# Graph attention and expert network on one core: the order of work on the sync, scalar and tensor engines

### What is the reference?

```python
# graph layer, on layernorm(x)
h = einsum('nf,fhd->nhd', x, W)
e = leaky_relu(a_src[src] + a_dst[dst], 0.2)
alpha = softmax of e over the edges of each dst node
x = x0 + relu(segment_sum(h[src] * alpha, dst) + bias)
# expert layer, on layernorm(x), 256 -> 512 -> 256, float32
topk_vals, topk_idx = top_k(x @ gate_w + gate_b, 2)
moe = sum over the two experts of softmax(topk_vals) * (relu(x @ w1[e] + b1[e]) @ w2[e] + b2[e])
x = x + layernorm(y + moe) * gamma + beta      # y: the layernormed input of this layer
```

### What does the change do?

In the loop over blocks, TensorE transposes the rows of a burst's first pair before the sums of its block, and ScalarE copies them to `xT` before the block's exponentials (both stood behind the block's sums). ScalarE runs the burst's two `rectify` with the second `turn` in between, and the block's standard deviation behind that turn (`deviation`, formerly ahead of the burst); the copy and store of the second pair (`drain`) move behind the exponentials of the next block. The sync engine loads a burst's rows ahead of the weights of its first up matmuls. At the end, the gate, places and lengths of block 48 stand ahead of the burst of that block on TensorE, and the blanking of the queues' tails ahead of that burst's second weights. In the last bursts two joins are served after each burst instead of one after each pair.

```diff
--- before.py
+++ after.py
@@ -838,18 +838,16 @@
             at = 4 * m + 2 * h + i if isinstance(m, int) else eng.snap(m * 4 + (2 * h + i), min_val=0, max_val=LIST - 1)
             return eng.value_load(lists[0:1, half, bass.ds(at, 1)], min_val=0, max_val=high)
 
-        def last_bursts(eng, body, between=lambda m, h: None):
+        def last_bursts(eng, body, between=lambda m: None):
 
             n = eng.value_load(bursts[0:1, 0:1], min_val=(LEAST_LAST + 3) // 4, max_val=LIST // 4)
             least = (LEAST_LAST + 3) // 4
             u0 = DONE_PAIRS // 2
             for m in range(least):
-                for h in range(2):
-                    body(u0 + m, m, h)
-                    between(m, h)
+                body(u0 + m, m)
+                between(m)
             with eng.Fori(least, n) as m:
-                for h in range(2):
-                    body(m + u0, m, h)
+                body(m + u0, m)
 
         block = ctx.enter_context(nc.Block())
 
@@ -905,11 +903,11 @@
                 nc.sync.sem_inc(sp_went, 1)
                 for i in range(2):
                     load_w1(1, i, e[1][i])
+                load_rows(u, part, at)
                 sp.wait_ge(pair_done, u * 2 + 1)
                 nc.sync.sem_inc(sp_went, 1)
                 for i in range(2):
                     load_w1(0, i, e[0][i])
-                load_rows(u, part, at)
 
             def load_second(u, at):
 
@@ -945,15 +943,15 @@
 
             def feed(b, p, k):
                 q = 1 - p
+
+                def second(u):
+                    load_second(u, lambda lists, h, i, high: listed(sp, lists, u, h, i, high))
+
+                once(sp, b, FIRST_BURST + 1, second)
                 if not (isinstance(b, int) and b == 0):
                     store_xy(b - 1, q)
                     if not (isinstance(b, int) and b == NB - 1):
                         load_record(b + 1, q)
-
-                def second(u):
-                    load_second(u, lambda lists, h, i, high: listed(sp, lists, u, h, i, high))
-
-                once(sp, b, FIRST_BURST + 1, second)
                 if p == 1 and not isinstance(b, int):
                     with sp.If((k & (PS // 2 - 1)) < 1):
                         part = sp.snap(((b >> 3) + 7) & 7).with_bounds(min_val=0, max_val=PARTS - 2)
@@ -977,24 +975,22 @@
 
             store_xy(NB - 1, 0)
             u = NB - 1 - FIRST_BURST
+            blank_tails(PARTS - 1, (PARTS - 1) & 1)
             load_second(u, lambda lists, h, i, high: listed(sp, lists, u, h, i, high))
-            blank_tails(PARTS - 1, (PARTS - 1) & 1)
-
-            def last(u, m, h):
+
+            def last(u, m):
                 def at(lists, h, i, high):
                     return listed_last(sp, lists, m, h, i, high)
 
-                if h == 0:
-                    load_first(u, PARTS - 1, at)
-                else:
-                    load_second(u, at)
+                load_first(u, PARTS - 1, at)
+                load_second(u, at)
 
             joins = iter(range(LAST_JOIN + 1, PS * (PARTS - 1) + 1))
 
-            def between(m, h):
-                t = next(joins, None)
-                if t is not None:
-                    load_xy(t, t % 2)
+            def between(m):
+                for t in (next(joins, None), next(joins, None)):
+                    if t is not None:
+                        load_xy(t, t % 2)
 
             last_bursts(sp, last, between)
             for t in joins:
@@ -1447,17 +1443,29 @@
                 for i in range(2):
                     nc.scalar.dma_start(queue_out[bass.ds(row + (2 * h + i) * P, P), :], rows_out[:, h, i, :]).then_inc(out_stored[h], 16)
 
-            def pair(u, h, part, at, row):
-                n = u * 2 + h
-                if h == 0:
-                    turn(n)
-                e = [at(owner, h, i, X - 1) for i in range(2)]
-                rectify(n, 0, e[0])
-                rectify(n, 1, e[1])
-                if h == 0:
-                    turn(n + 1)
-                move_out(n, u, h)
-                store(n, h, part, row)
+            def out_row(u):
+                if isinstance(u, int):
+                    return u % (2 * PS) * (4 * P)
+                return act.snap((u & (2 * PS - 1)) * (4 * P), min_val=0, max_val=(2 * PS - 1) * 4 * P)
+
+            def burst(u, part, at, row, between=lambda: None):
+
+                n = u * 2
+                act.wait_ge(lists_ready, part + 1)
+                e = [[at(owner, h, i, X - 1) for i in range(2)] for h in range(2)]
+                for i in range(2):
+                    rectify(n, i, e[0][i])
+                turn(n + 1)
+                between()
+                move_out(n, u, 0)
+                store(n, 0, part, row)
+                for i in range(2):
+                    rectify(n + 1, i, e[1][i])
+
+            def drain(u, part, row):
+
+                move_out(u * 2 + 1, u, 1)
+                store(u * 2 + 1, 1, part, row)
 
             def spread(t, q):
                 act.wait_ge(mean_ready_j, t + 1)
@@ -1470,6 +1478,7 @@
             def exps(b, p, k):
                 if not (isinstance(b, int) and b == 0):
                     gate(b - 1)
+                once(act, b, FIRST_BURST, lambda u: turn(u * 2))
                 windows, windows_before = windows_for(act, slots_of(act, b)), windows_before_of(act, b)
                 with nc.scalar.Fori(0, windows) as w:
                     seen = act.snap(w + windows_before)
@@ -1479,38 +1488,43 @@
                     if not (isinstance(b, int) and b == 0):
                         with nc.scalar.If(w < 1):
                             gate_exp(b - 1)
-                act.wait_ge(mean_ready, (b + 1) * 2)
-                nc.scalar.activation(square[:], xy_out[:, p, 0:D], ACT.Square, bias=neg_mean[:, 0:1],
-                                     accum_out=sq_sum[:]).then_inc(squared, 1)
-                act.wait_ge(squared, b + 1)
-                nc.scalar.activation(std[:], sq_sum[:], ACT.Sqrt, bias=eps[:, 0:1], scale=1.0 / D).then_inc(std_ready, 1)
-                once(act, b, FIRST_JOIN + 1, lambda t: spread(t, 1 - p))
-
-                def out_row(u):
-                    if isinstance(u, int):
-                        return u % (2 * PS) * (4 * P)
-                    return act.snap((u & (2 * PS - 1)) * (4 * P), min_val=0, max_val=(2 * PS - 1) * 4 * P)
-
-                def burst(u):
-                    act.wait_ge(lists_ready, part_of(u) + 1)
-                    for h in range(2):
-                        pair(u, h, part_of(u), lambda lists, h, i, high: listed(act, lists, u, h, i, high), out_row(u))
-
-                once(act, b, FIRST_BURST, burst)
+
+                def deviation():
+                    act.wait_ge(mean_ready, (b + 1) * 2)
+                    nc.scalar.activation(square[:], xy_out[:, p, 0:D], ACT.Square, bias=neg_mean[:, 0:1],
+                                         accum_out=sq_sum[:]).then_inc(squared, 1)
+                    act.wait_ge(squared, b + 1)
+                    nc.scalar.activation(std[:], sq_sum[:], ACT.Sqrt, bias=eps[:, 0:1], scale=1.0 / D).then_inc(std_ready, 1)
+                    once(act, b, FIRST_JOIN + 1, lambda t: spread(t, 1 - p))
+
+                once(act, b, FIRST_BURST + 1, lambda u: drain(u, part_of(u), out_row(u)))
+                if isinstance(b, int):
+                    deviation()
+                else:
+                    with act.If(b < FIRST_BURST):
+                        deviation()
+                    once(act, b, FIRST_BURST, lambda u: burst(u, part_of(u), lambda lists, h, i, high: listed(act, lists, u, h, i, high),
+                                                              out_row(u), deviation))
 
             alternating(nc.scalar, NB, exps)
             gate(NB - 1)
             gate_exp(NB - 1)
+            u = NB - 1 - FIRST_BURST
+            burst(u, part_of(u), lambda lists, h, i, high: listed(act, lists, u, h, i, high), out_row(u))
+            drain(u, part_of(u), out_row(u))
             act.wait_ge(lists_ready, PARTS)
             spreads = iter(range(LAST_JOIN, PS * (PARTS - 1)))
 
-            def last(u, m, h):
-                pair(u, h, PARTS - 1, lambda lists, h, i, high: listed_last(act, lists, m, h, i, high), m * (4 * P) + STEPS * P)
-
-            def between(m, h):
-                t = next(spreads, None)
-                if t is not None:
-                    spread(t, t % 2)
+            def last(u, m):
+                row = m * (4 * P) + STEPS * P
+                turn(u * 2)
+                burst(u, PARTS - 1, lambda lists, h, i, high: listed_last(act, lists, m, h, i, high), row)
+                drain(u, PARTS - 1, row)
+
+            def between(m):
+                for t in (next(spreads, None), next(spreads, None)):
+                    if t is not None:
+                        spread(t, t % 2)
 
             last_bursts(act, last, between)
             for t in spreads:
@@ -1559,8 +1573,6 @@
 
```

(25 more changed lines are left out.)

### What does the profiler show before the change?

One profiled execution on the slowest core, in us unless ns is written; L12 is line 12 of the kernel. 1 busy time (PEld: TensorE's weight loads), 2 busy tenths in 40 slices (PEclk: granted clock), 3 DMA queues, 4 the chain that ended last, 5 costly groups with the idle time before them and its releaser, 6 DMA issues.

```text
span 3306.8 us, 51558 instructions
## 1 busy us (share of the span) xinstructions
PE 2020.8 (61%) x7811; PEld 1306.0 (39%) x7812; DVE 1433.0 (43%) x4204; ACT 619.8 (19%) x1660; POOL 1986.3 (60%) x2112
## 2 busy tenths in 40 slices
PE   2740534443677777777777777777776777764561
PEld 1530211111444444444444454545454544543451
DVE  8720535354534444444454444444444444441113
ACT  1300010101122222222222222222122222221221
POOL 2357777777776676667666766576656655520203
PEclk9855766766788888888888888888888888876776
DMA  5434443434766566656566756575656756543552
GB/s 164 162 108 146 109 116 106 116 106 122 233 188 214 181 220 201 221 183 225 185 206 215 227 178 214 181 238 186 200 185 201 247 175 207 183 146 119 201 173 83
DMA packets 360277, 584.49 MB, mean 177 GB/s; under 512 B 56679, under 2 KB 235081, under 8 KB 359846
## 3 DMA queue, kind: packets, MB, share of 16 engines
q0 software_dynamic: 97680, 274.02, 27.9%
q1 hardware_dynamic: 235700, 282.96, 26.0%
q10 hardware_dynamic: 26496, 24.13, 2.1%
HBM read 493.79 MB, written 88.79 MB: 176 GB/s over the span
## 4 chain that ended last, share of the span: by engine, by line
PE 43%; issue 15%; POOL 9%; DVE 7%; ACTq 6%; ACT 6%; DMA 2%; SPq 2%; POOLq 1%; DVEq 1%; PEldq 0%
PE bank L1598 21%; PE bank L1581 10%; PE bank L1569 9%; POOL arena L1078 9%; PE bank L1578 3%; ACTq L1448 2%; ACTq L833 2%; ACT rows_out L1440 2%; DVE arena L1351 1%; ACTq L798 1%; DMA rows_in<-queue_in 1%; PE bank L1557 1%; ACT xT L1427 1%; ACT hT L1433 1%; ACT square L1483 1%
## 5 line engine op out<-in xcount | busy, mean ns | idle before, releaser
L1078 POOL DMA_INDIRECT arena<-table,nbr x1643 | 1577.6, 960 | 619.5 <-issue 614.1
L1598 PE MATMUL bank<-arena,ident 128*128 (+1 forms) x1712 | 872.2, 674 | 535.6 <-DVE arena L1351 535.6
L1598 PEld LDWEIGHTS bank<-arena,ident 128*128 128x128 f32 x1712 | 368.3, 219 | 1003.9 <-DVE arena L1351 540.5
L1351 DVE TENSOR_TENSOR arena<-arena,bank x428 | 488.9, 1214 | 17.4 <-issue 17.3
L1569 PE MATMUL bank<-xT,w_turn 128*128 128x128 f32 x1472 | 271.9, 370 | 194.4 <-ACT xT L1427 194.4
L1569 PEld LDWEIGHTS bank<-xT,w_turn 128*128 128x128 f32 x1472 | 263.4, 282 | 206.9 <-issue 195.5
L1433 ACT ACTIVATE hT<-bank,b_cols 128x128 f32<-128x128 f32 x736 | 205.3, 376 | 368.5 <-PE bank L1569 358.4
L1341 DVE TENSOR_REDUCE dsum<-bank 128x8 f32<-128x512 f32 x49 | 33.9, 692 | 504.8 <-ACT bank L1478 504.8
L1039 POOL DMA_INDIRECT queue_in<-xy_out,slot_now x98 | 99.4, 1015 | 208.1 <-DVEq L1198 178.2
L1581 PE MATMUL bank<-w_turn,hT 128*128 128x256 f32 x736 | 186.6, 397 | 42.1 <-ACT hT L1433 42.1
L1581 PE MATMUL bank<-w_down,hT 128*128 128x256 f32 x736 | 183.4, 392 | 0.0
(11 more groups left out here) (238 smaller groups left out, 2025.2 us busy)
## 6 DMA issues: line engine op xcount, KB each, us to landing
w_turn<-in_L_ffn_w_dram SPq DMA_DIRECT2D x184, 512.0 KB, 5.8
w_down<-in_L_ffn_w_dram SPq DMA_DIRECT2D x92, 512.0 KB
w_up<-in_L_ffn_w_dram SPq DMA_DIRECT2D x92, 512.0 KB, 5.4
arena<-table,nbr POOLq DMA_INDIRECT x1643
rows_in<-queue_in SPq DMA_DIRECT2D x184, 128.0 KB
queue_out<-rows_out ACTq DMA_DIRECT2D x184, 128.0 KB
queue_in<-zeros SPq DMA_DIRECT2D x98, 128.0 KB, 3.4
xy<-xy_out SPq DMA_DIRECT2D x49, 256.0 KB
```

Of the source, the lines that this page charges most:

```text
L1078: nc.gpsimd.indirect_dma_start(rows[p][:, s, :], None, table[:, :], bass.IndirectOffsetOnAxis(ap=nbr[:, p, s:s + 1], axis=0)).then_inc(row ...
L1351: nc.vector.tensor_tensor(group, group, prob[:, bass.ds(i * GS, GS), :].unsqueeze(3).to_broadcast([P, GS, H, HD]), ALU.mult).then_inc(weig ...
L1598: last = nc.tensor.matmul(ps_sum[p][:, :].rearrange("p (s d) -> p s d", s=2), ident[:], rows[p][:, bass.ds(i * GS + c, 2), 0:D], start=(st ...
```

### How long did it take before?

| | |
|---|---|
| time, median of 3 (range) | 3306.37 us (3297.14 to 3310.4) |
| profiled execution: time, span | 3308.61 us, 3306.8 us |
| mean granted TensorE clock | 0.783 of full speed |
| busy: PE, PE weight load | 2020.8 us (61%), 1306.0 us (39%) |
| busy: GpSimd (POOL) | 1986.3 us (60%) |
| busy: VectorE, ScalarE | 1433.0 us (43%), 619.8 us (19%) |
| HBM, mean over the span | 176 GB/s |

### What happened to the run time?

Run time went up by 0.57%.

The changed kernel takes 3322.64 us (median, 3316.46 to 3330.19) against 3304.72 us before in the same comparison: ratio 1.0057, 95% interval 1.0038 to 1.0076. It is slower by about 18 us; the forecast was 3176 us.

A forecast was written before the change was run, and what follows sets the result against it. The prediction took a ring of four engines to set the pace in blocks with bursts, GpSimd close behind. Its sum was 3306 - 140 (40 blocks) + 10 (the end) = 3176 us, range 3115 to 3250.

The forecast's parts named there:

- about nothing gained: Burst's end to next exponentials, 4.8 us: the store goes, a transposition with copy and perhaps a wait for rows come in.
- about 6 us less: End of the sums to the burst: deviation and normalisation leave this 7 us stretch, saving about 6 us a block.
- 3.5 us for each of 40 blocks: Blocks with bursts: they lose some 6 us each, GpSimd has 4.2 to give, 3.5 is taken, 140 us in all.
- The way to a slower time: Rows landing 7 us after issue hold up TensorE and ScalarE ahead of the sums: 3330 us; slower by over 0.5%, chance 0.08.
- The end: Block 48's gate overlaps a burst, perhaps 15 us gained; five last bursts wait for a later join, some 25 us lost.
- GpSimd as the limit: Blocks with bursts, 1500 to 2800 us: GpSimd waits for VectorE only about 102 us, 4.2 a block, which caps the gain.

### Why was the prediction wrong?

The main cause of the measured outcome is that the first transposition of a burst, and its copy, stand ahead of the block's sums on two engines that work in program order: the sums and exponentials of the block now wait for rows that they don't need. With nothing else undone than this place, the kernel took 3155.16 us instead of 3322.64, 4.4% under the 3300.24 us of the kernel before. TensorE waits 3.6 to 8.8 us for them in ordinary blocks, and 31 to 41 us in the first block of each part; these five blocks make some 125 of the 167 us.

- **"A transposition with its copy, and perhaps a wait for rows, come in: about nothing gained." This is the step that failed, and most of all that it was taken to hold for all 40 blocks alike.** The prediction set what comes in against the store that goes. But from the burst's end to the next exponentials the time went from 4.7 to 10.6 us in ordinary blocks (means of 30). In the block from 1518 us it went to 11.6 us (1554.9 to 1566.5), and 7.6 us of that is the wait for rows: they are issued behind the deviation, the reads of the burst's lists and the loads of its first down and second up weights, and land 6 us later. Ahead of the first block of a part the same stretch went from 4.9 to 35.1 us (means of four). The rows of such a block exist only once VectorE has made the part's lists and the sync engine has blanked 16 tails in 18.5 us. That chain stood beside the burst and the sums before and stands ahead of the sums now: 81.5 instead of 54.8 us, 133 us in all. With the transposition put back behind the sums in these five blocks alone, they took 54.9 us each and the kernel 3234.89 us. The average over 1300 us from which the 4.2 us of GpSimd's slack were taken holds three such blocks and shows none of them.
- **"With the first transposition done, the burst follows the sums at once: about 6 us less." The gap was read rightly and fell as forecast, but this was not the way to close it.** From the end of the sums to the up matmuls it fell from 7.5 to 1.6 us (means), and the wait for rows took back the same 5.9 us. To take the deviation out of that gap it is enough to put it behind the burst's second transposition: with that and all transpositions behind the sums the gap was 3.1 us, and the 35 ordinary blocks took 49.2 us, less than the 50.3 us with them ahead. When, in that kernel, the deviation alone was put back ahead of the burst, the gap was 7.3 us, the blocks took 51.1 us and the kernel 53 us more.
- **That the ordinary blocks gained about what was forecast is luck.** The prediction took 3.5 us for each of 40 blocks, 140 us, as what GpSimd could give of 6. The 35 ordinary ones gave 3.9 each, 136 us, but the two terms of the sum cancel, and the gain is the burst itself, which fell from 21.3 to 18.0 us and was in no forecast. Of these 3.3 us about 1.5 are the first up matmuls (271.9 us in 46 bursts before, 201.4 after; the last section has the clock), and 0.9 is a wait for `hT` that went from 42.1 to 0 us over the 46 bursts: before, it stood behind the first pair's store and two reads of lists on ScalarE.
- **The way to a slower time that the prediction named was right in its mechanism, and its 3330 us came near the measured time by luck.** It had the rows hold up TensorE and ScalarE ahead of the sums and eat all 6 us in every block. That is what they did in ordinary blocks (5.9 us). The time came out near 3330 since the gain of the ordinary blocks, which it did not have (136 us), and the loss of the five blocks, which it did not have either (133 us), cancel. The prediction priced the landing of the rows alone (7 us), and not what has to be done before they can be issued. The chain of waits does not show that for the kernel before, because nothing waited for it there; the sync queue's timeline does.
- **The end: right in kind.** The moves at block 48, its gate ahead of its burst above all, gave 18 us by the traces (15 forecast). The last bursts lost 34 us (25 forecast): 6.9 us each, because the sync engine's loads wait for a join that ScalarE serves after the second pair. With one join served after each pair again, the bursts took 33.3 instead of 41.3 us, and the kernel 3280.84 us.
- **GpSimd as the limit was right, and was not reached.** It had 4.2 us of slack a block; in the changed kernel it still waited 122 us of 1300 for VectorE. With the transpositions behind the sums that fell to 54 us, and the chain ran through the gathers. Beside that limit the later copy and store of the second pair gave nothing clear of noise (3161.55 us without it against 3155.16, with overlapping intervals of the ratios). With the deviation back ahead of the burst, where the chain ran through the sums and the burst, the exponentials followed the burst in 2.9 us instead of the 4.7 of the kernel before, so there the later store does take time out; no run put it back there.

The kernel with all transpositions behind the sums gained 145 us on the kernel before, and the place of the deviation is worth 53 of them. How the other 92 are shared was not tried. Two moves that the diff holds and no run took back alone are among them: the sync engine loads the second down weights ahead of the store of the block before, and ScalarE reads the experts of both pairs in one go. A further rival can be set aside: the deviation inside the burst makes ScalarE load a function table 39 times more (1.28 us each, 140 loads against 101), but the kernel that took 3155.16 us makes the same 140.

### What carries over to other kernels?

Before work that waits for a transfer is put ahead of other work on an engine that runs in program order, find out when its data can be there at the earliest, in each kind of iteration and not on average: the first iteration after a batch boundary may have a chain of its own behind it that is hidden today. If the aim is to take something out of a critical stretch, move that thing (here a deviation), not the one that waits behind it. And where two engines hand each other small services between large pieces of work, serving two at a time makes one of them wait for the larger piece.

### What did the runs show of the hardware?

- TensorE ran the first up matmuls behind a wait of 5.7 us at half clock. In the kernel before it sat from 1525.5 to 1531.25 waiting for `xT`, and the granted clock of the next 2 us was 0.50 (1.2 GHz); in the changed kernel the same matmuls follow the sums without that wait, at 1.00 (2.4 GHz), and the first 32 took 3.8 us instead of 5.2. The 1.4 us were in no forecast. The transposition that now stands behind the wait for rows pays in its turn: 1.11 instead of 0.65 us, at 0.50. Windows view, granted clock behind the busy time, first before, then after:

```profile
1531.20:1533.20 2.00, 1.95 (x9) 0.50 0.73 219
```

```profile
1536.90:1538.90 2.00, 2.00 (x18) 1.00 0.50 139
...
1512.10:1513.40 1.30, 1.11 (x4) 0.50 0.85 314
```

- Issuing a transfer is not small when its offset has to be read first. The 16 blanking transfers took 18.5 us on the sync engine, 1.16 us each: 0.33 us of issue, some 0.4 us for reading the offset, and the gaps between. Of the 30.55 us that TensorE stands in the block shown, some 15 pass before the last of them is issued (1722.5 to 1737.6). From issue to landing such a transfer takes 1.9 us (median, on the page of the changed kernel, below). The Trainium skill's page "DMA: Bandwidth & Descriptors" (Issuing engines are not separate DMA queues) calls the sequencer's time to initiate a DMA "usually small relative to the DMA itself". Here that holds of the issue alone, 0.33 us; with the reading of its offset and the gaps it is 1.16 us, more than half of the 1.9.

```profile
queue_in<-zeros SPq DMA_DIRECT2D x98, 128.0 KB, 1.9
```
